# Second product of the expert units: row blocks of 128 and 48 with five half-precision matmuls, in place of two blocks of 88 with six

## The chip, the cores and the metric

The kernel runs on one core of a Trainium2 chip. The metric is the device time of one execution in microseconds (us), as a median over runs. TensorE (PE, with its weight loads PEld), VectorE (DVE), ScalarE (ACT), GpSimd (POOL) and the queue of SyncE (SP) run side by side and meet at semaphores.

## What is computed

The input is `x` of shape (4, 1024, 256). It is normalised, and two things are added to it: causal attention with 16 heads, and a mixture of experts.

```python
xn = _layernorm(x, axis=-1)
x = x + attn(xn, Wq, bq, Wk, bk, Wv, bv, Wo, bo) + ffn(xn, gate_w, w_gate, w_up, w_down, ...)

# ffn: T = 4096 tokens, H = 256, E = 16 experts, K = 4 of them for each token, I = 176
topk_w, topk_idx = jax.lax.top_k(softmax(x @ gate_w.T), K)
a = silu(x @ w_gate[e]) * (x @ w_up[e])          # for each expert e, 176 wide
y = sum over e of combine[:, e] * (a @ w_down[e])
y = y + (silu(x @ sw_gate) * (x @ sw_up)) @ sw_down   # the shared expert, 352 wide
```

The second product is `a @ w_down[e]`: 176 inner rows, 256 columns.

## The kernel before

The program has three parts. `prepare` normalises the tokens in eight steps of 512 rows, makes queries, keys and values, and splits every weight into a high and a low half-precision part. `route` picks the experts and places each token in a list by expert. `attention_and_experts` does the rest.

In `prepare`, each step loads two experts: POOL issues three transfers for each (`load_expert`, gate, up and down weights) into the stages `gu` and `dn`. ACT writes the high parts (`weights_high`, L377 and L378) once all of them have landed (semaphore `gu_in`), and DVE the low parts (`weights_low`, L487 and L490). The next load of the same stage waits for `lo_made`. The down weights stand in `dn_w` as two row blocks of IP = 88 partitions, each with a high and a low part.

After `route`, POOL scatters 128 columns of the token list to memory (L923), loads it back and then gathers token rows (L934) and adds the results (L941).

The main loop goes over 16 head groups of 20 slots, 320 slots in all. Every slot holds attention work: a piece of the row maximum (`max_piece`, L1087 and L1070 on PE into `smp`, which DVE reduces at L1285), a piece of the scores (`score_piece`, L1112), the exponentials on ACT (L1423) and the products with the values (`values`, L1131). `max_piece` of a slot waits until DVE has reduced the piece before it, as there is one `smp`. Among these slots a planner spreads 208 expert units of 128 tokens each, 64 shared and 144 routed, each cut in two halves that lie two units apart:

- the first half: for a routed unit, `turn_rows` (L1167) and `columns` (L1440); then `gate_up` (six matmuls, L1191), the tanh on ACT (`gates`, L1429) and two DVE operations (`silu_times_up`, L1324 and L1329) that write `hf`, 128 tokens by 176, in single precision;
- the second half of unit v: `turn_h(v)` turns `hf` into PSUM `hp` with two transposes of 88 columns each (L1203), ACT copies the high part (`high_part`, L1435) to `h16`, DVE takes the rest (`low_part`, L1334). `down(v - 1)` (L1218) multiplies the unit before by its weights: for each of the two row blocks, high by high, high by low and low by high, six matmuls of 256 columns into `yp`. `turn_h` of the next unit waits for `low_part` (semaphore `hl_done`), and so does `turn_rows`.

In a slot with both halves, each engine does the second half first and the first half at the slot's end. Each engine's order is written out at build time; the semaphores only delay it.

Of the kernel before, what the change touches and what calls it, by code (L numbers as in the profile page):

```python
# [33 lines left out]
def token_mixer_with_experts(nc, x, wq, bq, wk, bk, wv, bv, wo, bo,  # L34
# [9 lines left out]
    IP = I // 2  # L44
# [13 lines left out]
    assert D == 256 and N % CH == 0 and I % 2 == 0 and DK == 16  # L58
# [16 lines left out]
    with keep:  # L75
# [16 lines left out]
        dn_w = sb("dn_w", [IP, EW, 2, 2, D], F16)  # L92
# [20 lines left out]
        s.TOPK, s.HC, s.IP, s.TT, s.CH, s.NCH, s.TPC, s.HG = TOPK, HC, IP, TT, CH, NCH, TPC, HG  # L113
# [36 lines left out]
def prepare(nc, s):  # L150
# [4 lines left out]
    I, IP, HG, SH = s.I, s.IP, s.HG, s.SH  # L155
# [3 lines left out]
    with ExitStack() as ctx:  # L159
# [9 lines left out]
        dn = sb("dn_stage", [IP, EPC, 2, D])  # L169
# [105 lines left out]
        def _(pool):  # L275
# [3 lines left out]
            def load_expert(n, g, u, d):  # L279
# [3 lines left out]
                pool.dma_start(dn[:, n], d.rearrange("(c p) n -> p c n", p=IP)).then_inc(gu_in[n], 16)  # L283
# [7 lines left out]
            last = pool.memset(s.keepk[:, :], 3.0e38)  # L291
# [34 lines left out]
            def step(c, p, first, last):  # L326
# [4 lines left out]
                for n in range(EPC):  # L331
                    e = c * EPC + n
                    pool.wait_ge(lo_made, 2 * (c * EPC + n + 1))
                    load_expert(n, *(w[bass.ds(e, 1)].rearrange("o r c -> (o r) c") for w in (s.w_gate, s.w_up, s.w_down)))
# [7 lines left out]
        def expert_parts(c, n):  # L342
# [3 lines left out]
                    [one(s.dn_w[:, e, a]) for a in range(2)])  # L346

        @block.scalar
        def _(act):
# [23 lines left out]
            def weights_high(c, n):  # L373
                (gh, _), (dh, _) = expert_parts(c, n)
                done = 0 if c is None else c + 1
                act.wait_ge(gu_in[n], 48 * (done + 1))
# [53 lines left out]
        def _(dve):  # L430
# [52 lines left out]
            def weights_low(c, n):  # L483
                (gh, gl), (dh, dl) = expert_parts(c, n)
# [5 lines left out]
                dve.scalar_tensor_tensor(out=dl, in0=dn[:, n], scalar=WS, in1=dh,  # L490
# [276 lines left out]
def attention_and_experts(nc, s):  # L767
    D, N, B, H, DK, HG, NG, KT, QC, CH, TT = s.D, s.N, s.B, s.H, s.DK, s.HG, s.NG, s.KT, s.QC, s.CH, s.TT
    STK, STM, VW = s.STK, s.STM, s.VW
    E, SH, I, IP, HC, UT, TOPK, T = s.E, s.SH, s.I, s.IP, s.HC, s.UT, s.TOPK, s.T  # L770
    Qs, Ks, Vs, qk_in, v_in = s.Qs, s.Ks, s.Vs, s.qk_in, s.v_in
    assert N == 2 * CH and HG == 4 and QC == 2
    with ExitStack() as ctx:
# [20 lines left out]
        hf = sb("hf", [P, FB, I])  # L794
        h16 = sb("h16", [IP, 2, 2, 2, P], F16)
# [10 lines left out]
        hp = turn[0:IP, 2 * P:4 * P]  # L806
# [257 lines left out]
        def _(pe):  # L1064
# [85 lines left out]
            def weights_of(t, e, *ix):  # L1150
                if isinstance(e, int):
                    return t[(slice(None), e) + ix]
                return t[(slice(None), bass.ds(e, 1)) + ix].rearrange("p o i -> p (o i)")
# [23 lines left out]
            def gate_up(v):  # L1177
# [11 lines left out]
                for a, b in PASSES:  # L1189
                    for h in range(HC):  # L1190
                        last = pe.matmul(gup[:, 0:2 * I], XC[:, x % 2, a, h], weights_of(s.gu_w, e, b, h, slice(0, 2 * I)),  # L1191
# [4 lines left out]
            def turn_h(v):  # L1196
# [5 lines left out]
                for c in range(2):  # L1202
                    last = pe.transpose(hp[:, c * P:(c + 1) * P], hf[:, v % FB, c * IP:(c + 1) * IP], s.ident[:, :])  # L1203
# [3 lines left out]
            def down(v, projected):  # L1207
# [8 lines left out]
                for c in range(2):  # L1216
# [280 lines left out]
```

## Time and profile before

| | us |
|---|---|
| median of the runs | 1357.51 |
| lowest run | 1356.36 |
| the profiled execution, its own time | 1359.88 |
| span of the profiled execution, first to last instruction | 1358.3 |
| busy in the span: PE, DVE, ACT, POOL | 996.8, 857.9, 651.6, 582.1 |

The span leaves 1.6 us of the profiled execution's time outside of it, and this execution took 2.4 us more than the median. Read by stage, the span is `prepare` up to about 150 us, `route` to 175, the scatters on POOL to 343, the main loop from about 367 to 1310, and the merging of the results at the end. A busy share is an average over one stretch; whether an operation sets the time is read from the waits around it and from the chain of work that ended last.

### The profile page before, as it was taken

The numbers are of one execution on the slowest core, as the hardware profiler recorded it, in microseconds if no ns is written. First come the engines' busy times: TensorE is split into PE (matmuls) and PEld (weight loads), VectorE is DVE, ScalarE is ACT, GpSimd is POOL, SyncE is SP. The second block draws the span as 40 slices with busy tenths as digits, with TensorE's granted clock in tenths as the row PEclk, the third lists the DMA queues.
The fourth block names the chain that finished last, engine by engine and source line by source line (L and its number), as shares of the span: only waits on it lengthen the run. The fifth ranks groups of instructions, "written<-read, shape, count | busy, mean of one in ns | idle before, by whom it ended". The sixth has DMA issues, their size and how long they took to land.

```text
span 1358.3 us, 26391 instructions
## 1 busy us (share of the span) xinstructions
PE 996.8 (73%) x8630; PEld 520.6 (38%) x8630; DVE 857.9 (63%) x1787; ACT 651.6 (48%) x1219; POOL 582.1 (43%) x527
## 2 busy tenths in 40 slices
PE   2788020010299999898989989998998999989881
PEld 1555010000044444444544444454444445444441
DVE  6888741000188887886767677777767677677421
ACT  3778100000054545454566666556666655666640
POOL 6333067777300000004456656436655643566531
PEclk9888555555599999998999999999999999999986
DMA  6899440000113132323635445354535435343438
GB/s 175 272 293 281 124 148 1 1 16 19 39 51 111 49 104 75 93 57 63 110 62 115 69 99 94 58 108 67 112 58 106 91 68 92 72 80 63 76 47 153
DMA packets 102284, 128.01 MB, mean 94 GB/s; under 512 B 25513, under 2 KB 86202, under 8 KB 101650
## 3 DMA queue, kind: packets, MB, share of 16 engines
q0 software_dynamic: 41632, 60.79, 25.0%
q1 hardware_dynamic: 60530, 65.59, 16.5%
q8 instruction: 77, 1.26, 0.4%
q14 instruction: 45, 0.37, 0.1%
HBM read 72.16 MB, written 57.82 MB: 96 GB/s over the span
## 4 chain that ended last, share of the span: by engine, by line
PE 46%; DVE 12%; another core or an unknown queue 10%; issue 9%; DMA 3%; ACT 3%; POOL 1%; SPq 1%; ACTq 0%; POOLq 0%; DVEq 0%
PE gup L1191 10%; PE pvp L1131 9%; PE outs L1218 7%; DVE part L1285 7%; PE smp L1087 5%; PE turn L1203 4%; PE stp L1112 3%; PE outs L1138 3%; PE turn L1167 2%; PE smp L1070 1%; DVE probs L1357 1%; DVE sg L1324 1%; DVE hf L1329 1%; DMA rb<-rsum_d 1%
## 5 line engine op out<-in xcount | busy, mean ns | idle before, releaser
L1423 ACT ACTIVATE probs<-stp 128x1024 f32<-128x1024 f32 (+1 forms) x320 | 300.3, 938 | 426.6 <-PE stp L1112 207.6
L1285 DVE TENSOR_REDUCE part<-smp 128x2 f32<-128x256 f32 (+2 forms) x372 | 346.1, 951 | 130.0 <-remote 83.2
L934 POOL DMA_INDIRECT XG<-xrow_d,slots x144 | 147.7, 1026 | 299.8 <-DMA out<-Y 254.4
L1191 PE MATMUL gup<-gu_w,XC 128*128 (+1 forms) x1248 | 229.5, 321 | 29.5 <-issue 18.9
L1087 PE MATMUL smp<-Ks,Qs 48*128 48x128 f16 (+2 forms) x744 | 112.3, 340 | 109.7 <-DVE part L1285 88.1
L1218 PE MATMUL outs<-dn_w,h 88*128 (+1 forms) x1248 | 181.0, 276 | 0.2 <-issue 0.2
L941 POOL DMA_INDIRECT out<-Y,slots x72 | 118.1, 1640 | 142.5 <-ACT Y L1456 116.7
L1131 PE MATMUL pvp<-probs,Vs 128*32 128x512 f32 (+3 forms) x1536 | 167.9, 510 | 4.7 <-DVE probs L1357 4.0
L941 POOL DMA_INDIRECT acc_d<-Y,slots x72 | 116.8, 1622 | 124.9 <-ACT Y L1456 107.9
L1324 DVE SCALAR_TENSOR_TENSOR sg<-th,gup 128x176 f32<-128x176 f32 x208 | 70.0, 337 | 144.6 <-ACT th L1429 94.7
L1191 PEld LDWEIGHTS gup<-gu_w,XC 128*128 128x128 f16 x1248 | 115.4, 99 | 99.6 <-issue 42.6
L923 POOL DMA_INDIRECT slot_d<-entry,slot_i x128 | 124.4, 972 | 41.7 <-issue 41.7
L1218 PEld LDWEIGHTS outs<-dn_w,h 88*128 88x128 f16 x1248 | 121.2, 98 | 30.4 <-issue 4.5
L1435 ACT ACTIVATE h<-turn 88x256 f16<-88x256 f32 x208 | 78.3, 377 | 105.7 <-PE turn L1203 98.4
L1334 DVE TENSOR_TENSOR h<-turn,h 88x256 f16<-88x256 f32 x208 | 86.5, 416 | 65.2 <-ACT h L1435 57.4
L1112 PE MATMUL stp<-Qs,Ks 50*128 50x512 f16 (+3 forms) x768 | 117.3, 329 | 11.3 <-issue 6.0
L1087 PEld LDWEIGHTS smp<-Ks,Qs 48*128 48x128 f16 x744 | 28.8, 94 | 208.5 <-DVE part L1285 147.9
L1203 PE MATMUL turn<-ident,hf 128*88 128x128 f32 x416 | 86.3, 289 | 17.5 <-issue 11.1
L1357 DVE TENSOR_TENSOR probs<-probs,keepk 128x512 f32<-128x512 f32 x128 | 87.5, 683 | 4.1 <-ACT probs L1423 4.1
L1440 ACT ACTIVATE XC<-turn 128x512 f16<-128x512 f16 x144 | 85.4, 593 | 4.8 <-PE turn L1167 3.9
L1429 ACT ACTIVATE th<-gup 128x176 f32<-128x176 f32 x208 | 66.5, 320 | 42.2 <-PE gup L1191 22.9
L1456 ACT ACTIVATE Y<-outs,slots 128x256 f32<-128x256 f32 x144 | 68.0, 472 | 36.7 <-PE outs L1218 31.7
(168 smaller groups left out, 1068.8 us busy)
## 6 DMA issues: line engine op xcount, KB each, us to landing
rb<-rsum_d SPq DMA_DIRECT2D x64, 128.0 KB
Ks<-k_d SPq DMA_DIRECT2D x96, 64.0 KB
Qs<-q_d SPq DMA_DIRECT2D x96, 64.0 KB
v_d<-V SPq DMA_DIRECT2D x8, 544.0 KB, 4.6
Vs<-v_d SPq DMA_DIRECT2D x16, 272.0 KB, 3.2
acc_d<-YA SPq DMA_DIRECT2D x1, 4224.0 KB
X<-L_attn_x POOLq DMA_DIRECT2D x8, 512.0 KB, 5.1
xrow_d<-XR SPq DMA_DIRECT2D x8, 512.0 KB, 5.1
```

Of the source, the lines that this page charges most:

```text
L923: pool.indirect_dma_start(s.slot_d, bass.IndirectOffsetOnAxis(ap=s.slot_i[:, i:i + 1], axis=0), s.entry[:, i, :], None).then_inc(scattered ...
L934: pool.indirect_dma_start(XG[:, q].rearrange("p a c t -> p (a c t)"), None, s.xrow_d, bass.IndirectOffsetOnAxis(ap=slots[:, r, 0:1], axis= ...
L941: pool.indirect_dma_start((s.out, s.acc_d)[r % 2], bass.IndirectOffsetOnAxis(ap=slots[:, r, 0:1], axis=0), Y[:, r % YB], None, compute_op= ...
L1087: last = pe.matmul(banks[:, e, col:col + w], Qs[rows, buf, j, t * P:(t + 1) * P], Ks[rows, buf, j, k0:k0 + w], start=i == 0, stop=k0 + w < ...
L1112: last = pe.matmul(stp[:, e, i * w:(i + 1) * w], Ks[rows, buf, j, t * P:(t + 1) * P], Qs[rows, buf, j, q * CH + q0:(q + 1) * CH], start=i ...
L1131: last = pe.matmul(pvp[32 * h:32 * h + 32, q0:CH], Vs[:, buf, o:o + 2 * DK], probs[:, st % PB, h * w:(h + 1) * w], start=t == 0, stop=t == ...
L1191: last = pe.matmul(gup[:, 0:2 * I], XC[:, x % 2, a, h], weights_of(s.gu_w, e, b, h, slice(0, 2 * I)), start=n == 0, stop=n == 5)
L1203: last = pe.transpose(hp[:, c * P:(c + 1) * P], hf[:, v % FB, c * IP:(c + 1) * IP], s.ident[:, :])
L1218: last = pe.matmul(yp, h16[:, v % 2, a, c], weights_of(s.dn_w, e, b, c, slice(0, D)), start=begin and n == 0, stop=end and n == 5)
L1285: last = dve.tensor_reduce(part[:, g % 2, k0 // CH, :, j, t], banks[:, :, col:col + w], AX.X, ALU.max)
L1357: dve.tensor_tensor(block, block, s.keepk[:, :].rearrange("p (h k) -> p h k", h=1).broadcast_to([P, 4, P]), ALU.min).then_inc(masked, 1)
L1423: act.activation(to, of, ACT.Exp, scale=float(DK) ** -0.5 / QS ** 2).then_inc(exp_done, 1)
```

## The change

The 176 inner rows are cut into a block of 128 and a tail of 48. `dn_w` gets 128 partitions and four parts: the high and the low part of the first block, a part 2 that holds the tail's high part twice (partitions 0 to 47 and 64 to 111), and a part 3 with the tail's low part. `h16` gets three blocks: block 0 and block 2 are the high and the low part of the first 128 rows, and block 1 holds the tail's high part in partitions 0 to 47 and its low part in 64 to 111. One matmul over 112 rows of block 1 and part 2 then gives high by high and low by high at once.

What follows from it on each engine: `hf` is 256 wide with 80 columns of zeros, and both transposes load 128 columns instead of 88; `down` has five matmuls; `high_part` covers 128 partitions; `low_part` is two DVE operations of 128 columns instead of one of 256; `weights_low` has one operation more for each expert; POOL issues five transfers for each expert instead of three, and two memsets more.

```diff
-        dn_w = sb("dn_w", [IP, EW, 2, 2, D], F16)
+        dn_w = sb("dn_w", [P, EW, 4, D], F16)
...
-                pool.dma_start(dn[:, n], d.rearrange("(c p) n -> p c n", p=IP)).then_inc(gu_in[n], 16)
+                pool.dma_start(dn[:, n, 0], d[0:P, :]).then_inc(gu_in[n], 16)
+                for r in (0, P // 2):
+                    pool.dma_start(dn[r:r + IT, n, 1], d[P:I, :]).then_inc(gu_in[n], 16)
...
+            last = pool.memset(dn[:, :, 1], 0.0)
...
-                act.wait_ge(gu_in[n], 48 * (done + 1))
+                act.wait_ge(gu_in[n], 80 * (done + 1))
...
-                dve.scalar_tensor_tensor(out=dl, in0=dn[:, n], scalar=WS, in1=dh,
+                dve.scalar_tensor_tensor(out=dl, in0=dn[:, n, 0:1], scalar=WS, in1=dh,
+                                         op0=ALU.mult, op1=ALU.subtract).then_inc(lo_made, 1)
+                dve.scalar_tensor_tensor(out=tl[0:IT], in0=dn[0:IT, n, 1:2], scalar=WS, in1=th[0:IT],
...
-        hf = sb("hf", [P, FB, I])
-        h16 = sb("h16", [IP, 2, 2, 2, P], F16)
+        hf = sb("hf", [P, FB, 2 * P])
+        h16 = sb("h16", [P, 2, 3, P], F16)
...
+            pool.memset(hf[:, :, I:], 0.0).then_inc(a_const, 1)
...
+            DOWN = ((0, P, 0), (0, P, 1), (2, P, 0), (1, P // 2 + IT, 2), (1, IT, 3))
...
-                    last = pe.transpose(hp[:, c * P:(c + 1) * P], hf[:, v % FB, c * IP:(c + 1) * IP], s.ident[:, :])
+                    last = pe.transpose(hp[:, c * P:(c + 1) * P], hf[:, v % FB, c * P:(c + 1) * P], s.ident[:, :])
...
-                for c in range(2):
-                    for a, b in PASSES:
-                        last = pe.matmul(yp, h16[:, v % 2, a, c], weights_of(s.dn_w, e, b, c, slice(0, D)),
-                                         start=begin and n == 0, stop=end and n == 5)
-                        n += 1
+                for block, rows, part in DOWN:
+                    last = pe.matmul(yp, h16[0:rows, v % 2, block], weights_of(s.dn_w, e, rows, part, slice(0, D)),
+                                     start=begin and n == 0, stop=end and n == len(DOWN) - 1)
+                    n += 1
...
-                dve.tensor_tensor(h16[:, v % 2, 1].rearrange("i c t -> i (c t)"), hp,
-                                  h16[:, v % 2, 0].rearrange("i c t -> i (c t)"), ALU.subtract).then_inc(hl_done, 1)
+                dve.tensor_tensor(h16[:, v % 2, 2], hp[:, 0:P], h16[:, v % 2, 0], ALU.subtract)
+                dve.tensor_tensor(h16[P // 2:P // 2 + IT, v % 2, 1], hp[0:IT, P:2 * P], h16[0:IT, v % 2, 1],
+                                  ALU.subtract).then_inc(hl_done, 1)
...
-            dve.wait_ge(a_const, 1)
+            dve.wait_ge(a_const, 3)
```

On PE, a stretch of the first head group, with the second half of a unit and then a slot's attention work and the next unit's first half, before:

```order
L1203 MATMUL turn<-ident,hf 88x128 x2
L1218 MATMUL outs<-dn_w,h 128x256 x6
L1087 MATMUL smp<-Ks,Qs 128x512 x2
L1112 MATMUL stp<-Qs,Ks 128x128 x4
L1191 MATMUL gup<-gu_w,XC 128x352 x6
```

The same stretch after (line numbers shift by up to ten; `turn` holds `hp`, `outs` holds `yp`, `h` is `h16`):

```order
L1213 MATMUL turn<-ident,hf 128x128 x2
L1227 MATMUL outs<-dn_w,h 128x256 x5
L1093 MATMUL smp<-Ks,Qs 128x512 x2
L1118 MATMUL stp<-Qs,Ks 128x128 x4
L1201 MATMUL gup<-gu_w,XC 128x352 x6
```

Nothing moves against anything else; one matmul is gone and the transposes give 128 rows each. In POOL's order, the first two experts of `prepare` before:

```order
L281 DMA gu_stage<-L_ffn_w_gate 128x2x176
L282 DMA gu_stage<-L_ffn_w_up 128x2x176
L283 DMA dn_stage<-L_ffn_w_down 88x2x256
L281 DMA gu_stage<-L_ffn_w_gate 128x2x176
L282 DMA gu_stage<-L_ffn_w_up 128x2x176
L283 DMA dn_stage<-L_ffn_w_down 88x2x256
L277 DMA X<-L_attn_x 128x4x256
```

And after:

```order
L281 DMA gu_stage<-L_ffn_w_gate 128x2x176
L282 DMA gu_stage<-L_ffn_w_up 128x2x176
L283 DMA dn_stage<-L_ffn_w_down 128x256
L285 DMA dn_stage<-L_ffn_w_down 48x256 x2
L281 DMA gu_stage<-L_ffn_w_gate 128x2x176
L282 DMA gu_stage<-L_ffn_w_up 128x2x176
L283 DMA dn_stage<-L_ffn_w_down 128x256
L285 DMA dn_stage<-L_ffn_w_down 48x256 x2
L277 DMA X<-L_attn_x 128x4x256
```

Two transfers more stand behind each expert's third, ahead of the next expert's and of the next load of `x`.

On DVE, a stretch of the first two head groups' border, from one second half to the next slot's start, before:

```order
L1334 TENSOR_TENSOR h<-turn,h 88x256
L1342 SCALAR_TENSOR_TENSOR Y<-outs,xs 128x256
L1285 TENSOR_REDUCE part<-smp 128x2
L1324 SCALAR_TENSOR_TENSOR sg<-th,gup 128x176
L1329 SCALAR_TENSOR_TENSOR hf<-sg,gup 128x176
```

And after:

```order
L1343 TENSOR_TENSOR h<-turn,h 128x128
L1344 TENSOR_TENSOR h<-turn,h 48x128
L1352 SCALAR_TENSOR_TENSOR Y<-outs,xs 128x256
L1294 TENSOR_REDUCE part<-smp 128x2
L1333 SCALAR_TENSOR_TENSOR sg<-th,gup 128x176
L1338 SCALAR_TENSOR_TENSOR hf<-sg,gup 128x176
```

The reduction of the row maximum and the unit's two products come behind one operation more.

## Rows read from the trace of the kernel before

**Rows 1.** The page's first part: busy us, share of the span, instructions.

```profile
PE 996.8 (73%) x8630; PEld 520.6 (38%) x8630; DVE 857.9 (63%) x1787; ACT 651.6 (48%) x1219; POOL 582.1 (43%) x527
```

**Rows 2.** Two stretches of the main loop: length, busy us and instructions by engine.

```profile
420.00:600.00 180.00, 166.00 (x1501) 83.21 (x1501) 148.58 (x294) 90.63 (x163) 0.00 (x0) 1.00 0.29 82
600.00:800.00 200.00, 182.73 (x1620) 94.72 (x1620) 144.81 (x260) 119.18 (x222) 104.57 (x79) 0.97 0.47 88
```

**Rows 3.** The chain that ended last: the page's shares by engine, the view's by line.

```profile
PE 46%; DVE 12%; another core or an unknown queue 10%; issue 9%; DMA 3%; ACT 3%; POOL 1%; SPq 1%; ACTq 0%; POOLq 0%; DVEq 0%
...
by line: another core or an unknown queue 10.2%; PE gup L1191 10.1%; PE pvp L1131 9.2%; issue 9.1%; PE outs L1218 7.5%; DVE part L1285 6.5%; PE smp L1087 5.2%; PE turn L1203 3.9%; PE stp L1112 3.4%; PE outs L1138 3.1%; PE turn L1167 2.2%; P
```

**Rows 4.** Order of time in two slots: start us, us, engine, line, idle before.

```profile
806.06 0.42 PE L1203 MATMUL turn<-ident,hf 128*88 128x128 f32 x2
806.32 0.88 PE L1218 MATMUL outs<-dn_w,h 88*128 x6
...
807.74 1.29 DVE L1285 TENSOR_REDUCE part<-smp 128x2 f32<-128x256 f32 x2 [0.39 <-PE smp L1070]
...
813.14 1.22 DVE L1285 TENSOR_REDUCE part<-smp 128x2 f32<-128x1024 f32 x1
813.20 0.42 PE L1203 MATMUL turn<-ident,hf 128*88 128x128 f32 x2
813.46 0.82 PE L1218 MATMUL outs<-dn_w,h 88*128 x6
814.41 0.10 PEld L1087 LDWEIGHTS smp<-Ks,Qs 48*128 48x128 f16 x2 [0.42 <-DVE part L1285]
```

**Rows 5.** A wait from 400 to 1330 us: in total, times, longest.

```profile
PEld smp L1087 <- DVE part L1285: 78.3, 111, 3.3
```

**Rows 6.** Single lines on PE: durations in ns, least, median, most.

```profile
L1218 PEld LDWEIGHTS outs<-dn_w,h x1248: 95/96/152, 372.8 to 1315.2; 88*128 88x128 f16 x179
L1218 PE MATMUL outs<-dn_w,h x1248: 269/273/421, 372.9 to 1315.4; 88*128 x124, 88*128 88x256 f16 x55
...
L1203 PEld LDWEIGHTS turn<-ident,hf x416: 118/123/197, 354.4 to 1305.0; 128*88 128x88 f32 x139
...
L1098 PEld LDWEIGHTS smp<-ident,rmax x16: 93/94/102, 294.5 to 1252.1; 128*32 128x32 f32 x16
...
L1138 PEld LDWEIGHTS outs<-woP,OT x200: 186/190/190, 625.6 to 1330.7; 128*128 128x128 f32 x100
...
L1191 PEld LDWEIGHTS gup<-gu_w,XC x1248: 95/98/152, 302.1 to 1298.9; 128*128 128x128 f16 x179
```

**Rows 7.** DVE groups (busy us, mean ns), and four operations in a row.

```profile
L1334 DVE TENSOR_TENSOR h<-turn,h 88x256 f16<-88x256 f32 x208 | 86.5, 416 | 65.2 <-ACT h L1435 57.4
...
L477 DVE SCALAR_TENSOR_TENSOR V<-vp,bvb 128x128 f32<-128x128 f32 x64 | 14.2, 284 | 7.1 <-PE vp L575 7.0
...
113.65 0.89 DVE L477 SCALAR_TENSOR_TENSOR V<-vp,bvb 128x128 f32<-128x128 f32 x4 [0.32 <-PE vp L575]
```

**Rows 8.** Weight loads of the first and last step, and line L283.

```profile
27.98 0.71 POOL L281 DMA_DIRECT2D gu_stage<-L_ffn_w_gate  x1 [7.40 <-DVE dn_w L490]
...
29.39 0.76 POOL L283 DMA_DIRECT2D dn_stage<-L_ffn_w_down  x1
...
35.25 0.77 ACT L377 ACTIVATE gu_w<-gu_stage 128x704 f16<-128x704 f32 x1
...
138.34 0.79 ACT L377 ACTIVATE gu_w<-gu_stage 128x704 f16<-128x704 f32 x1 [2.18 <-DMA dn_stage<-L_ffn_w_down]
...
L283 POOL DMA_DIRECT2D dn_stage<-L_ffn_w_down x16: 758/762/767, 29.4 to 132.6; - x16
...
DMA to landing us min/median/max: 3.8/5.7/6.7
```

**Rows 9.** A memset and the scatters on POOL, ahead of the main loop.

```profile
175.01 0.31 POOL L918 MEMSET YA<- 128x256 f32 x1
...
L923 POOL DMA_INDIRECT slot_d<-entry,slot_i x128 | 124.4, 972 | 41.7 <-issue 41.7
```

More of the change, by code:

```diff
@@ L43, in token_mixer_with_experts @@
     HC = D // P
-    IP = I // 2
+    IT = I - P
     TT = T // P
@@ L57, in token_mixer_with_experts @@
     VW = 4 * (DK + 1)
-    assert D == 256 and N % CH == 0 and I % 2 == 0 and DK == 16
+    assert D == 256 and N % CH == 0 and 0 < IT <= 48 and DK == 16
     nc.disable_value_cache = True
@@ L154, in prepare @@
     D, E, HC, H, DK, TT, TPC, CH, NCH = s.D, s.E, s.HC, s.H, s.DK, s.TT, s.TPC, s.CH, s.NCH
-    I, IP, HG, SH = s.I, s.IP, s.HG, s.SH
+    I, IT, HG, SH = s.I, s.IT, s.HG, s.SH
     MO = D // P
@@ L168, in prepare @@
         gu = sb("gu_stage", [P, EPC, HC, 2, I])
-        dn = sb("dn_stage", [IP, EPC, 2, D])
+        dn = sb("dn_stage", [P, EPC, 2, D])
         X = sb("X", [P, 2, TPC, D])
@@ L290, in _ @@
                 pool.memset(t[:, :, :], 0.0)
-            last = pool.memset(s.keepk[:, :], 3.0e38)
+            pool.memset(s.keepk[:, :], 3.0e38)
+            last = pool.memset(dn[:, :, 1], 0.0)
             last.then_inc(const_set, 1)
@@ L345, in expert_parts @@
             return ([one(s.gu_w[:, e, a]).rearrange("p c (a i) -> p c a i", a=2) for a in range(2)],
-                    [one(s.dn_w[:, e, a]) for a in range(2)])
+                    [one(s.dn_w[:, e, 0:3:2])] + [one(s.dn_w[:, e, a:a + 1]) for a in range(4)])
         @block.scalar
@@ L483, in weights_low @@
             def weights_low(c, n):
-                (gh, gl), (dh, dl) = expert_parts(c, n)
+                (gh, gl), (_, dh, dl, th, tl) = expert_parts(c, n)
                 done = n if c is None else SH + c * EPC + n
@@ L805, in attention_and_experts @@
         xp = turn[:, 0:2 * P].bitcast(F16)
-        hp = turn[0:IP, 2 * P:4 * P]
+        hp = turn[:, 2 * P:4 * P]
         yp = outs[:, 0]
@@ L1148, in project, with weights_of @@
                 project_groups(wop, t, 0, HG).then_inc(wo_done, 1)
-            def weights_of(t, e, *ix):
+            def weights_of(t, e, rows, *ix):
                 if isinstance(e, int):
-                    return t[(slice(None), e) + ix]
-                return t[(slice(None), bass.ds(e, 1)) + ix].rearrange("p o i -> p (o i)")
+                    return t[(slice(0, rows), e) + ix]
+                return t[(slice(0, rows), bass.ds(e, 1)) + ix].rearrange("p o i -> p (o i)")
+            DOWN = ((0, P, 0), (0, P, 1), (2, P, 0), (1, P // 2 + IT, 2), (1, IT, 3))
             experts = {}
@@ L1190, in gate_up @@
                     for h in range(HC):
-                        last = pe.matmul(gup[:, 0:2 * I], XC[:, x % 2, a, h], weights_of(s.gu_w, e, b, h, slice(0, 2 * I)),
+                        last = pe.matmul(gup[:, 0:2 * I], XC[:, x % 2, a, h], weights_of(s.gu_w, e, P, b, h, slice(0, 2 * I)),
                                          start=n == 0, stop=n == 5)
@@ L1328, in silu_times_up @@
                     dve.wait_ge(hT_done, v - FB + 1)
-                dve.scalar_tensor_tensor(out=hf[:, v % FB], in0=sg[:, :], scalar=0.5 * HS / (XS * WS) ** 2,
+                dve.scalar_tensor_tensor(out=hf[:, v % FB, 0:I], in0=sg[:, :], scalar=0.5 * HS / (XS * WS) ** 2,
                                          in1=gup[:, I:2 * I], op0=ALU.mult, op1=ALU.mult).then_inc(hf_done, 1)
@@ L1434, in high_part @@
                     act.wait_ge(y_done, v - 1)
-                act.activation(h16[:, v % 2, 0].rearrange("i c t -> i (c t)"), hp, ACT.Copy).then_inc(hh_done, 1)
+                act.activation(h16[:, v % 2, 0:2].rearrange("i c t -> i (c t)"), hp, ACT.Copy).then_inc(hh_done, 1)
             def columns(r):
```

8 lines of the change are left out of this document (4 added, 4 removed).

## The prediction

> **What bounds the kernel now.** First the page's busy shares [rows 1]: PE leads with 73% of the span and DVE follows with 63%, but both are means over stages. The busy time by stretch is the second view: in the main loop PE works 166.0 of 180 us early on and 182.7 of 200 later, DVE 148.6 and 144.8 [rows 2]. So the loop, some 940 of the 1358 us, is close to PE-bound, with DVE 17 us behind in the first of these stretches. The third view is the chain of work that ended last [rows 3]: 46% of the span lies on PE, 12% on DVE, and the second product alone, line L1218, holds 7.5% or 101.9 us. Its busy time counts 208 groups of six matmuls, so a good part of them, not all, are on the chain.
>
> Two slots show both cases [rows 4]. At 806 us PE leads: the transposes and the six matmuls follow one another, and DVE stood idle ahead of its reduction for 0.39 us until PE's mask was done. A matmul less here lets everything behind it start earlier. At 813 us DVE leads: its reduction runs from 813.14 to 814.36, and PE's next max piece starts at 814.41, though the six matmuls, started at 813.46, took only 0.82. A matmul less here is spent waiting. The waits say how often that is [rows 5]: PE's weight loads for a max piece waited for that reduction 111 times in 320 slots, for 78.3 us in sum.
>
> **The matmul that goes.** Six matmuls last 0.82 us [rows 4] and a single one 0.273 in the median [rows 6], so they follow at (0.82 - 0.273) / 5 = 0.109 us. PE loses 208 x 0.109 = 22.8 us of work. Only what lies on the chain counts at first: one sixth of 101.9 us, that is **17.0 us** (156 groups' worth at 0.109).
>
> That the stationary rows grow from 88 to 128 or 112 I price at nothing: loads of 128 columns in half precision have the same length with 88 rows as with 128, 96 and 98 ns [rows 6], and they lie under the matmul ahead of them.
>
> **The wider transposes.** The moving operand stays at 128 columns; the single-precision load grows from 88 to 128 columns. That form with transposes isn't in the loop of before. From below, a load with 32 columns takes 94 ns and with 88 columns 123, so 0.52 ns for a column and 21 ns for 40 more; from above, the loads of 128 columns for the output projection, which is no transpose, take 190, so 67 ns more [rows 6]. It could also cost nothing where the load lies under earlier work. Of two loads, the second lies under the first transpose: the pair takes 0.26 us from its start to that of the next group [rows 4]. I take 21 ns once for a unit, as lines L1098 and L1203 are the same kind of operation: 156 x 0.021 = **3.3 us** back; 10.5 with 67 ns. In the Trainium skill, TensorE: Matmul & The Clock Gate, section LDWEIGHTS, a load takes its columns over 1.2 per ns, which for 40 more columns is an estimate of 33 ns; with it this term would be 5.2 us and the forecast 1.2 us later, and no row of this trace has the wider load.
>
> **The split on DVE.** One operation of 256 columns took 416 ns. Four operations of 128 columns out of PSUM in a row took 0.89 us and one alone 0.284 [rows 7], so a second one adds (0.89 - 0.284) / 3 = 0.202 and a pair takes 0.486: 70 ns more, 208 x 0.070 = 14.6 us of DVE work. Behind it in DVE's queue wait the reduction, whose end PE waits for, and the two products of the next unit; `turn_rows` and the next `turn_h` wait for its semaphore. At DVE's 12% of the chain that is **1.7 us**; the least is nothing (DVE idles 0.39 us ahead of the first reduction in rows 4), the most the whole 14.6. The Trainium skill, VectorE: DVE Perf Modes, section on the TRN2 errata, speaks against many small operations: each pays a fixed 120 cycles from PSUM, at 0.96 GHz an estimate of 125 ns. By it the chain would bear 3.1 us instead, and the forecast would be 0.9 us later; the trace's pair has 70 ns.
>
> ACT's `high_part` keeps its 256 columns and goes from 88 to 128 partitions; I price it at nothing. Even 100 ns more for each unit, 20.8 us of work, would be 0.6 us at ACT's 3% of the chain [rows 3].
>
> **What is given back in the loop.** 17.0 - 3.3 - 1.7 = 12.0 us. Where the next max piece waits for DVE, the gain ahead of it is lost, and that is the case in 111 of 320 slots; (320 - 111) / 320 = 0.65, so **7.8 us** stay.
>
> **Ahead of the loop.** POOL issues two transfers more for each of 18 experts, 0.76 us each [rows 8]. ACT waits for all of an expert's transfers. In most steps they land microseconds early, but in two they don't. In the last step ACT stood idle for 2.18 us until the down weights landed [rows 8], and nothing comes behind that step but `route`: two more issues make it 1.5 us longer. In the first step the down weights were issued at 29.39 and take 5.7 to land, so 35.1, and ACT starts at 35.25; with 1.5 more it waits 1.4, of which I count 1.0, since PE is then still at the value products. The two products' split of `weights_low` costs 18 x 0.070 = 1.3 us on a DVE that hardly idles there. POOL's memset of `hf` is like that of L918, 0.3 us [rows 9], and stands right ahead of the 128 scatters, which take 124.4 + 41.7 = 166 us in a row and set the loop's start. The memset of `dn` and the four transfers more at the very start delay POOL by some 3.6 us, which is less than the 7.40 us that it then idles until the stage is free [rows 8]. Sum: 1.5 + 1.0 + 1.3 + 0.3 = **4.1 us** later; between 0.3, if landings overlap and DVE's slack takes the rest, and 4.5.
>
> **Forecast.** -7.8 + 4.1 = -3.7 us. The profiled execution took 1359.88, so it would be 1356.2; the median of the runs is 1357.5, so **1353.8 us**.
>
> **Rival: PE sets everything.** If the chain's other links move along with PE, all 208 groups count: 208 x (0.109 - 0.021) = 18.3, less 4.1: 14.2 faster, 1343.3; with loads at no cost and only 1.5 ahead of the loop, 1336. For it speak PE's 91 to 92% in the loop, against it the 111 waits.
>
> **Rival: DVE takes the lead, slower than before.** The split stands right ahead of the reduction in slots like the one at 813 us, and there DVE already sets the pace. If PE's gain is spent in those waits altogether and the split adds its 70 ns in each of the 111 slots: 7.8 + 4.1 = 11.9 slower, 1369.4; with all 208 units, 14.6 + 4.1 = 18.7 slower, 1376.2. It decides from the point where a slot's DVE work exceeds PE's; on average that isn't reached, as PE's lead of 17 us early in the loop [rows 2] shrinks by 0.158 us for each of the 40 or so units there (208 in 940 us), about 6. Against it speaks also that later DVE is busy only 72% of the time.
>
> **Rival: the transposes eat it.** With loads 67 ns longer, 17.0 - 10.5 - 1.7 = 4.8, of which 3.1 stay, less 4.1: 1.0 slower, 1358.5. The change would then not do what it says: five matmuls instead of six, in the same PE time.
>
> **How the numbers follow.** The forecast gets 0.55, PE alone 0.20, DVE 0.13, the transposes 0.12. The range runs from 1341, which takes in most of the first rival, to 1366, which takes in the third and the near part of the second; what lies outside has about 0.17. A measurement here tells some 2% from no change, 27 us. Faster than 1330 would need more than all 22.8 us: 0.03. Slower than 1385 would need more than the second rival's most: 0.02. Within: 0.95.
>
> **What would show it.** In the profile of after: L1218's successor with 1040 matmuls in place of 1248 which follow one another at the old 0.109 us; single-precision loads of 128 columns with a median near 144 ns, and not 190; DVE pairs of about 0.49 us; ACT's last weight step waiting near 3.7 us; PE's waits for the reduction longer in sum than 78 us, by some of the 4 us given back; the first slots of the loop about 4 us later. The prediction is wrong if those waits don't grow, if the scatters start no later, or if DVE's pair costs no more than one operation.

## The result, and the profile after

| | before | after |
|---|---|---|
| median of the runs, us | 1360.42 | 1375.85 |
| profiled execution, its own time, us | 1359.88 | 1372.18 |
| span, us | 1358.3 | 1370.5 |

The ratio of after to before is 1.0118, with a 95% interval from 1.0090 to 1.0146: some 16 us slower (0.0118 x 1360), where 1353.8 was predicted and the range ended at 1366. One run of before took 2439.95 us and has no part in the ratio. The change is far from the 27 us that the prediction took for what can be told in one comparison, but the interval leaves the sign plain.

Four views of after answer to the rows of before. The page's first part, beside [rows 1], has exactly 208 matmuls less and 9.3 us less work on PE, in place of the 22.8 of the prediction; DVE has 39.6 us more, in place of 14.6:

```profile
PE 987.5 (72%) x8422; PEld 515.0 (38%) x8422; DVE 897.5 (65%) x2013; ACT 653.1 (48%) x1219; POOL 592.6 (43%) x565
```

The two stretches of [rows 2]: in the first one, DVE's busy time rose by 4.2 us and PE's fell by 5.2, so that PE idles 19.2 us in place of 14.0. The chain's shares (after) say the same: PE 47%, DVE 14% where [rows 3] had 46 and 12, and the second half of the divided low part, L1344, now stands in it by itself.

```profile
420.00:600.00 180.00, 160.82 (x1386) 78.39 (x1387) 152.76 (x332) 85.89 (x154) 0.00 (x0) 0.98 0.27 79
600.00:800.00 200.00, 179.06 (x1584) 93.65 (x1582) 151.00 (x303) 118.41 (x221) 96.72 (x74) 0.98 0.44 85
```

```profile
PE 47%; DVE 14%; another core or an unknown queue 11%; issue 9%; DMA 2%; ACT 2%; SPq 1%; POOL 0%; ACTq 0%; POOLq 0%; DVEq 0%
PE gup L1201 10%; PE pvp L1137 9%; DVE part L1294 7%; PE outs L1227 7%; PE smp L1093 5%; PE turn L1213 4%; PE stp L1118 4%; PE turn L1177 3%; PE outs L1144 3%; PE smp L1076 1%; DVE probs L1367 1%; DVE sg L1333 1%; DVE hf L1338 1%; DVE h L1344 1%
```

The waits from 400 to 1330 us, beside [rows 5] (in total, times, longest): the weight loads of the max piece wait 88.4 us for DVE's reduction in place of 78.3. The second row is new in this size: loads of the second product that were held back with nothing named, 158 of them (before: 4.5 us, 21 of them).

```profile
PEld smp L1093 <- DVE part L1294: 88.4, 116, 2.8
...
PEld outs L1227 <- issue: 34.3, 158, 0.4
```

**Where the time is lost.** From the exponentials of the second slot to those of the 81st, four head groups with the 64 shared units, after takes 240.3 us and before 230.9. From there to the last slot it is 717.1 against 714.1. Ahead of the loop it is 1.0: the first scatter starts at 177.54 in place of 176.47. The end is 1.1 shorter. So the first four groups hold 9.4 of the span's 12.2 us.

Of these differences only the 9.4 us stand out from what single executions differ by. The four groups took 240.3 and 241.3 us in the two traces with the change's low part as it is (after and the second kernel below), and 229.5 to 232.5 in the other eleven. The rest of the loop took 713.4 to 730.4 us in the thirteen traces, and the first scatter started at 176.47, 177.00 and 177.23 in the three whose work ahead of the loop is that of before. So neither the 3.0 us behind these groups nor the 1.0 ahead of the loop can be told from none.

A part of the 9.4 us goes with TensorE's clock. In these groups of after the granted clock fell from 2.4 to 1.2 GHz twice, for 3.4 us at 449.7 and at 511.1; the stretch from 420 to 600 has 0.98 above and 1.00 in [rows 2]. In the 10 us ahead of each fall PE was busy for 7.28 us, in the same stretches of before for 8.57 and 8.41. The second kernel below has the same two falls; the first and the third, without the shift, have none from 420 to 600, and three later ones without it have one, at other times. At half the clock the two falls cost at most 3.4 us together, by estimate; whether they follow from PE's idle time isn't shown.

**Where it is lost in a slot.** Single lines of after, to be read beside [rows 6, 7] (nanoseconds: least, median, most):

```profile
L1213 PEld LDWEIGHTS turn<-ident,hf x416: 137/141/230, 354.0 to 1318.1; 128*128 128x128 f32 x139
...
L1227 PEld LDWEIGHTS outs<-dn_w,h x1040: 92/97/152, 374.6 to 1328.6; 128*128 128x128 f16 x105, 112*128 112x128 f16 x35, 48*128 48x128 f16 x34
...
L1343 DVE TENSOR_TENSOR h<-turn,h x208: 228/291/293, 370.8 to 1319.5; 128x128 f16<-128x128 f32 x104
...
L1344 DVE TENSOR_TENSOR h<-turn,h x208: 283/284/286, 371.1 to 1319.8; 48x128 f16<-48x128 f32 x104
```

None of them is long for its kind. What is long lies between them, and the order of time shows it (start, us, engine, line):

```profile
483.30 0.42 PEld L1227 LDWEIGHTS outs<-dn_w,h 128*128 128x128 f16 x4
...
483.41 0.81 PE L1227 MATMUL outs<-dn_w,h 128*128 128x256 f16 x5
...
483.94 0.09 PEld L1227 LDWEIGHTS outs<-dn_w,h 48*128 48x128 f16 x1 [0.21 <-issue]
484.15 0.29 DVE L1343 TENSOR_TENSOR h<-turn,h 128x128 f16<-128x128 f32 x1
...
484.15 0.64 PE L1137 MATMUL pvp<-probs,Vs 128*32 128x256 f32 x8
484.46 0.28 DVE L1344 TENSOR_TENSOR h<-turn,h 48x128 f16<-48x128 f32 x1
484.77 0.42 DVE L1352 SCALAR_TENSOR_TENSOR Y<-outs,xs 128x256 f32<-128x256 f32 x1
```

On DVE the second half starts 0.31 us behind the first one, after its end at 484.44, and the next operation again only after the second's end at 484.74. The medians over 208 units are 304 ns from start to start, and 32 ns from the second's end to what follows at once. In before, the next operation started 79 ns ahead of L1334's end. From the start of the low part to the next operation it is thus 304 + 284 + 32 = 620 ns, where before it was 420 - 79 = 341: **0.28 us more for each unit**, not 0.07.

On PE the load of the last matmul, with 48 rows, isn't done ahead like the others: four loads take 0.42 us in a row, the first 0.11 us ahead of its matmul, and PEld was idle for 0.21 before the fifth. The five matmuls start 109, 109, 109 and 207 ns apart (medians of 208 groups), so five last as long as six did. In this slot the values' matmuls follow, 0.74 us after the group's start; in before the same two groups at the same place in the program were 0.75 apart:

```profile
477.35 0.82 PE L1218 MATMUL outs<-dn_w,h 88*128 88x256 f16 x6
478.10 0.64 PE L1131 MATMUL pvp<-probs,Vs 128*32 128x256 f32 x8
```

### The profile page after: what moved, and what is told of

Read it like the earlier page. It is cut to its first block, busy times and chain, and to the rows that moved or that the text cites. A ratio compares the mean times of both kernels' runs of the same rounds, so it can differ in the third digit from the quotient of the medians.

```text
span 1370.5 us, 26153 instructions
## 1 busy us (share of the span) xinstructions
PE 987.5 (72%) x8422; PEld 515.0 (38%) x8422; DVE 897.5 (65%) x2013; ACT 653.1 (48%) x1219; POOL 592.6 (43%) x565
## 4 chain that ended last, share of the span: by engine, by line
PE 47%; DVE 14%; another core or an unknown queue 11%; issue 9%; DMA 2%; ACT 2%; SPq 1%; POOL 0%; ACTq 0%; POOLq 0%; DVEq 0%
PE gup L1201 10%; PE pvp L1137 9%; DVE part L1294 7%; PE outs L1227 7%; PE smp L1093 5%; PE turn L1213 4%; PE stp L1118 4%; PE turn L1177 3%; PE outs L1144 3%; PE smp L1076 1%; DVE probs L1367 1%; DVE sg L1333 1%; DVE hf L1338 1%; DVE h L1344 1%
## 5 line engine op out<-in xcount | busy, mean ns | idle before, releaser
L1201 PE MATMUL gup<-gu_w,XC 128*128 (+1 forms) x1248 | 229.8, 321 | 21.8 <-issue 16.9
L1093 PE MATMUL smp<-Ks,Qs 48*128 48x128 f16 (+2 forms) x744 | 122.6, 340 | 122.0 <-issue 57.8
L947 POOL DMA_INDIRECT out<-Y,slots x72 | 114.7, 1594 | 149.8 <-ACT Y L1466 122.0
L1227 PE MATMUL outs<-dn_w,h 128*128 (+5 forms) x1040 | 174.8, 277 | 0.4
L1118 PE MATMUL stp<-Qs,Ks 50*128 50x512 f16 (+3 forms) x768 | 129.5, 330 | 14.8 <-issue 7.5
L1445 ACT ACTIVATE h<-turn 128x256 f16<-128x256 f32 x208 | 79.4, 382 | 112.1 <-PE turn L1213 101.2
L1227 PEld LDWEIGHTS outs<-dn_w,h 128*128 128x128 f16 (+2 forms) x1040 | 99.8, 97 | 58.1 <-issue 36.0
L1093 PEld LDWEIGHTS smp<-Ks,Qs 48*128 48x128 f16 x744 | 32.8, 94 | 199.5 <-DVE part L1294 114.3
L1213 PE MATMUL turn<-ident,hf 128*128 128x128 f32 x416 | 89.1, 296 | 23.0 <-issue 14.4
L1343 DVE TENSOR_TENSOR h<-turn,h 128x128 f16<-128x128 f32 x208 | 59.8, 287 | 62.4 <-ACT h L1445 56.6
L1213 PEld LDWEIGHTS turn<-ident,hf 128*128 128x128 f32 x416 | 42.7, 141 | 117.5 <-issue 107.1
L1439 ACT ACTIVATE th<-gup 128x176 f32<-128x176 f32 x208 | 66.4, 319 | 40.5 <-PE gup L1201 22.4
```

Of the source, the lines that this page charges most:

```text
L947: pool.indirect_dma_start((s.out, s.acc_d)[r % 2], bass.IndirectOffsetOnAxis(ap=slots[:, r, 0:1], axis=0), Y[:, r % YB], None, compute_op= ...
L1093: last = pe.matmul(banks[:, e, col:col + w], Qs[rows, buf, j, t * P:(t + 1) * P], Ks[rows, buf, j, k0:k0 + w], start=i == 0, stop=k0 + w < ...
L1118: last = pe.matmul(stp[:, e, i * w:(i + 1) * w], Ks[rows, buf, j, t * P:(t + 1) * P], Qs[rows, buf, j, q * CH + q0:(q + 1) * CH], start=i ...
L1227: last = pe.matmul(yp, h16[0:rows, v % 2, block], weights_of(s.dn_w, e, rows, part, slice(0, D)), start=begin and n == 0, stop=end and n = ...
```

## The theories

**Shift.** DVE's second half reads rows 0 to 47 and writes rows 64 to 111; that is why it waits for the first one's end, and the next operation for its own. In the shared groups PE waits for DVE's reduction behind it. **Tile.** The 48-row matmul makes PE run dry. Rivals: the **split** itself (two operations instead of one), the wider **transposes**, and the work **ahead of the loop**. Each kernel below undoes or adds one of these. Ratios are to the kernel before in the same session, with 95% intervals; 0.001 is 1.4 us. Its median was 1365.44 us for the first four kernels, 1367.39 for the next three and 1361.77 for the last four, so times of different sessions aren't to be compared directly.

## Shift and tile undone, one at a time and together

The first kernel is after without the shift:

```diff
+        hlow = sb("hlow", [P, P], F16)
-                dve.tensor_tensor(h16[P // 2:P // 2 + IT, v % 2, 1], hp[0:IT, P:2 * P], h16[0:IT, v % 2, 1],
+                dve.tensor_tensor(hlow[0:IT, :], hp[0:IT, P:2 * P], h16[0:IT, v % 2, 1],
```

> The changed kernel, but DVE's second operation of the low part writes the tail's low part to a tile of its own at partitions 0 to 47, which nothing reads; so the tail's low-by-high term is left out of the product (its rows in the 112-row matmul are zeros), and PE's instructions stay as they are. Theory 1 (the operation that reads at partition 0 and writes at partition 64 isn't overlapped with its neighbours on DVE): the pair and the step to the next operation take about 0.40 us in place of 0.615, DVE's busy time falls by some 30 us, and the kernel gives back most of its loss: 1360 to 1366, at 1.000 to 1.005 of before. Rival (two operations cost that much wherever they write): 1374 to 1378, pitch unchanged near 0.30. Rival (the loss is on PE, or ahead of the loop): 1372 to 1378 with a shorter pair.

Measured: 1372.02 us, ratio 1.0043 [1.0023, 1.0063]. The two halves overlap again, as its rows show; from start to start it is 207 ns, and the operation behind starts 75 ns ahead of the second's end.

```profile
480.98 0.29 DVE L1344 TENSOR_TENSOR h<-turn,h 128x128 f16<-128x128 f32 x1
481.19 0.27 DVE L1345 TENSOR_TENSOR hlow<-turn,h 48x128 f16<-48x128 f32 x1
```

The four groups of shared units take 230.4 us, as before the change. Where PE's wait for the reduction was, the waits from 400 to 620 us tell; first before, then after, then this kernel:

```profile
PEld smp L1087 <- DVE part L1285: 18.4, 27, 1.8
...
PE smp L1087 <- DVE part L1285: 6.4, 11, 1.4
```

```profile
PEld smp L1093 <- DVE part L1294: 26.3, 29, 2.2
PE smp L1093 <- DVE part L1294: 14.2, 21, 1.9
```

```profile
PEld smp L1094 <- DVE part L1295: 21.9, 30, 1.9
...
PE smp L1094 <- DVE part L1295: 9.2, 16, 1.6
```

In sum 24.8, 40.5 and 31.1 us: the shift makes PE wait 9.4 us more here, about as much as these groups lose. The second kernel is after with a last matmul over 112 rows, the weights' part 3 filled to match:

```diff
-            DOWN = ((0, P, 0), (0, P, 1), (2, P, 0), (1, P // 2 + IT, 2), (1, IT, 3))
+            DOWN = ((0, P, 0), (0, P, 1), (2, P, 0), (1, P // 2 + IT, 2), (1, P // 2 + IT, 3))
```

> The changed kernel, but its fifth matmul runs over 112 rows instead of 48 (the low weights of the tail are made in all partitions, so it adds the low-by-low term); DVE's low part stays shifted. Theory 2 (the matmul of 48 rows makes PE drain ahead of its weight load, 0.207 us in place of 0.109, so that five matmuls last as long as six did): the five follow at 0.109, PE's weight loads of the second product no longer sit idle 0.2 us in each group, and 3 to 8 us come back, mostly behind the first four head groups: 1368 to 1373. Rival (the 48 rows cost nothing, since PE has to drain once anyway ahead of the 48-row max piece): 1375 to 1378.

Measured: 1378.79, 1.0094 [1.0072, 1.0116]. The matmuls start 113 ns apart at the most, not 207, and the shared groups still take 241.3 us. Of the 3 to 8 us that were to come back, 3.3 show against after (0.0024), which the intervals don't tell from none. The third kernel has both edits.

> Both edits together: the tail's low part unshifted and unread (its low-by-high term left out), and the fifth matmul over 112 rows. What then remains of the change is five matmuls at full pace, transposes of 128 columns, a DVE pair without a shift and the longer weight loads. Theories 1 and 2 together: faster than before, 1350 to 1357, as the prediction had it. If only theory 1 holds: as with the first edit alone, 1360 to 1366. Rival (DVE's pair or the front eat PE's gain anyway): 1358 to 1364.

Measured: 1366.40, 1.0010 [0.9985, 1.0036]. From the second kernel to this one only the shift goes, and with it 0.0084; from the first one only the short tile, and with it 0.0033. Against after itself, from another session, the two are worth 0.0075 and 0.0024. So the shift costs 10 to 11 us, clear of the intervals, and the tile 3 to 5, which they hardly tell from none. The forecast for both edits together, 1350 to 1357, was missed: without shift and tile the change is as slow as before, not faster. What is left of it is taken apart below.

Why the tile costs so little, with 0.1 us in 208 groups, is seen in what follows a group. The values follow 56 times, and there the group's start to theirs is 0.64 us in this kernel and 0.74 in after:

```profile
475.94 0.71 PE L1228 MATMUL outs<-dn_w,h 128*128 128x256 f16 x5
476.58 0.64 PE L1138 MATMUL pvp<-probs,Vs 128*32 128x256 f32 x8
```

In 148 groups it is the scores or their maximum that follow, on 48 to 50 rows. In before they started 205 ns after the last matmul; behind the short tile they start 6 ns after it. The stop then seems only moved ahead by one matmul: in groups that wait for nothing else, the fourth matmul behind starts 0.71 us after the group's start in after and in this kernel alike, and 0.82 in before. What is lost is 56 x 0.103 = 5.8 us of PE time.

## The split alone, and a matmul less alone

The kernel before, with its low part in two operations of 128 columns, both from rows 0 on:

```diff
-                dve.tensor_tensor(h16[:, v % 2, 1].rearrange("i c t -> i (c t)"), hp,
-                                  h16[:, v % 2, 0].rearrange("i c t -> i (c t)"), ALU.subtract).then_inc(hl_done, 1)
+                dve.tensor_tensor(h16[:, v % 2, 1, 0], hp[:, 0:P], h16[:, v % 2, 0, 0], ALU.subtract)
+                dve.tensor_tensor(h16[:, v % 2, 1, 1], hp[:, P:2 * P], h16[:, v % 2, 0, 1],
+                                  ALU.subtract).then_inc(hl_done, 1)
```

> The kernel before, with the low part as two DVE operations of 128 columns over the same 88 partitions in place of one of 256; nothing else changes. Theory 1: only the split's own 0.07 us for each unit, 14.6 us of DVE work, of which 1 to 5 us show: 1361 to 1365. Rival (splitting alone is the cost): 1370 to 1376, with a pitch of 0.30 between the two.

Measured: 1370.45, 1.0042 [1.0023, 1.0061]; 207 ns from start to start. The price that the prediction had for a pair (0.202) is right, but of 14.6 us of DVE work 5.7 come through (3.1 to 8.3 by the interval), not 1.7. The kernel before without its sixth matmul:

```diff
-                    for a, b in PASSES:
+                    for a, b in PASSES[:3 - c]:
```

> The kernel before without the last of its six matmuls (the second block's low-by-high term is left out), nothing else changed: the first term of the prediction by itself. The prediction's rows: one sixth of 101.9 us, 17.0 us, of which 0.65 stay, 11 us: 0.992 of before. Theory after the first runs (the waits give back more): 3 to 7 us, 0.995 to 0.998. If every unit counts: 22.8 us, 0.983.

Measured: 1358.49, 0.9928 [0.9902, 0.9954], 9.8 us. The prediction's term, 17.0 x 0.65 = 11.0, is inside the interval; the 3 to 7 us that the runs so far had suggested were too few.

## Five matmuls without the split

After with one unshifted operation for the whole low part and both tail matmuls over 112 rows (`h16` has four blocks):

```diff
-            DOWN = ((0, P, 0), (0, P, 1), (2, P, 0), (1, P // 2 + IT, 2), (1, IT, 3))
+            DOWN = ((0, P, 0), (0, P, 1), (2, P, 0), (1, P // 2 + IT, 2), (3, P // 2 + IT, 2))
...
-                dve.tensor_tensor(h16[:, v % 2, 2], hp[:, 0:P], h16[:, v % 2, 0], ALU.subtract)
-                dve.tensor_tensor(h16[P // 2:P // 2 + IT, v % 2, 1], hp[0:IT, P:2 * P], h16[0:IT, v % 2, 1],
-                                  ALU.subtract).then_inc(hl_done, 1)
+                dve.tensor_tensor(h16[:, v % 2, 2:4].rearrange("i c t -> i (c t)"), hp,
+                                  h16[:, v % 2, 0:2].rearrange("i c t -> i (c t)"), ALU.subtract).then_inc(hl_done, 1)
```

> The change with nothing added on DVE: one operation of 256 columns makes both low parts, unshifted, as before; part 2 of the down weights holds the tail's high part at partitions 0 to 47 and its low part at 64 to 111, and serves both tail matmuls over 112 rows. The rows 64 to 111 of the activations are zeros, so the tail's high-by-low term is left out. Left of the change: five matmuls at full pace, transposes of 128 columns, the longer weight loads. Theory (PE's matmul is worth about as much as both edits together showed beyond the split alone, some 0.4 %): 0.995 to 0.998 of before. The prediction's own terms without the split, (17.0 - 3.3) x 0.65 - 4.1 = 4.8 us: 0.9965. Rival (PE's saving is given back in the waits altogether): 1.000 or above.

Measured: 1364.97, 0.9995 [0.9973, 1.0017]. Against 0.9928 this plan gives back most of what a matmul less gains, if not all, and its forecast of 0.995 to 0.998 was missed.

Some of that is lost ahead of the loop, where this kernel differs from after. Its last weight operation for each expert (L496, on DVE) reads and writes rows 64 to 111, while the operations around it start at row 0. It starts 449 ns after the one ahead, where after's L495, on rows 0 to 47, starts 336 after it (medians of 18), and what follows at once starts 31 ns after its end, not 75 ahead of it. The first scatter comes at 180.01 us, and at 179.22 in the next kernel, which has this operation too; in after it comes at 177.54. This also says what the hold goes by: L496 reads and writes the same rows, so it isn't the distance between its input and its output, but the change of rows from one operation to the next.

For the plan to be whole, the tail's columns of `hf` must stand there twice ahead of the transposes; a kernel in which ACT copies them:

```diff
-                pe.wait_ge(hf_done, v + 1)
+                pe.wait_ge(twice, v + 1)
...
+            def tail_twice(v):
+                act.wait_ge(hf_done, v + 1)
+                act.activation(hf[:, v % FB, P + P // 2:P + P // 2 + IT], hf[:, v % FB, P:P + IT],
+                               ACT.Copy).then_inc(twice, 1)
```

> The same, complete: ACT copies the 48 tail columns of the activations to columns 192 to 239 ahead of the transposes (208 operations of 48 columns, ahead of the next unit's tanh), so that the rows 64 to 111 hold the tail again and every term is there. No DVE operation more than before, no shift, no short matmul. Theory: ACT, busy 48 % and on 3 % of the chain, takes it for up to 2 us: 0.996 to 1.000 of before, the first form of this change that isn't slower. Rival (the copy stands ahead of the tanh, whose end DVE and PE wait for, and costs its 0.2 us in many of 208 units): 1.004 to 1.015.

Measured: 1375.07, 1.0057 [1.0035, 1.0079], so the forecast of at most 1.000 was missed and its rival came. The copy brings a wait that after doesn't have: PE's transposes wait for it, from 400 to 1330 us as follows. In the plan before this one they waited for DVE's `hf` instead, for 11.0 us. How much of the price is this wait, and how much the copy's place ahead of the tanh, stays open.

```profile
PEld turn L1214 <- ACT hf L1449: 22.6, 42, 1.5
```

## Where the gain of the plan without the split went

Four kernels take the rest apart, all from the kernel before: its transposes of 128 columns, then ACT's and DVE's operations over 128 rows as well, then five matmuls on top of these; and, by itself, five transfers for each expert.

```diff
-                    last = pe.transpose(hp[:, c * P:(c + 1) * P], hf[:, v % FB, c * IP:(c + 1) * IP], s.ident[:, :])
+                    last = pe.transpose(hpw[:, c * P:(c + 1) * P], hf[:, v % FB, c * IP:c * IP + P], s.ident[:, :])
```

> Edit: the kernel before, with both transposes of a unit loading 128 columns instead of 88 (hf 216 wide, zeros at the end); six matmuls, one operation on VectorE, 88 rows used. Open is where some 9 us of the gain of a matmul less (ratio 0.9928) went in the kernel with five matmuls and an unshifted, undivided low part (0.9995). Theory 'wider loads': each load takes some 18 ns more, 208 x 0.018 = 3.7 us at most, so a ratio of 1.0015 to 1.003. Rival 'the transposes eat it': a weight load that no longer lies under other work costs more than its own length, 9 us, 1.0065. Rival 'not there': 0.999 to 1.001.

Measured: 1362.36, 1.0016 [0.9994, 1.0038]. The load has 141 ns in the median, 18 more than with 88 columns.

```diff
-        h16 = sb("h16", [IP, 2, 2, 2, P], F16)
+        h16 = sb("h16", [P, 2, 2, 2, P], F16)
...
-        hp = hpw[0:IP]
+        hp = hpw
```

> Edit: as the kernel before with wider transposes, and in addition the high part on ScalarE and the low part on VectorE work on 128 rows instead of 88 (the matmuls use 88). Theory 'rows are free' (as the prediction priced them): the same ratio as with the wider transposes alone, within 0.001, ScalarE's copy near 380 ns and VectorE's operation near 416. Rival 'rows cost': 3 us or more beyond it, 0.002 and up, with a longer operation to be seen on one of the two engines.

Measured: 1363.06, 1.0016 [0.9993, 1.0039], so rows are free to within this measurement, as in its groups (busy, mean ns), which have 4 ns more than with 88 rows:

```profile
L1336 DVE TENSOR_TENSOR h<-turn,h 128x256 f16<-128x256 f32 x208 | 87.4, 420 | 67.2 <-ACT h L1437 59.3 <-issue 6.7
L1437 ACT ACTIVATE h<-turn 128x256 f16<-128x256 f32 x208 | 79.3, 381 | 108.5 <-PE turn L1205 103.0 <-issue 5.5
```

The kernel before with its down weights in three transfers:

```diff
-                pool.dma_start(dn[:, n], d.rearrange("(c p) n -> p c n", p=IP)).then_inc(gu_in[n], 16)
+                pool.dma_start(dn[:, n, 0], d[0:IP, :]).then_inc(gu_in[n], 16)
+                for r in (0, 40):
+                    rows = 40 if r == 0 else 48
+                    pool.dma_start(dn[r:r + rows, n, 1], d[IP + r:IP + r + rows, :]).then_inc(gu_in[n], 16)
```

> Edit: the kernel before, with five transfers for each expert in the preparation instead of three (the down weights in three pieces), nothing else. The prediction counted 1.5 us in the last step and 1.0 in the first, ratio 1.0018, with the main loop's first slot 2.5 us later. Theory from the changed kernel's trace, where the loop began 1.0 us later: 1.0 us, 1.0007. Rival: the transfers are the missing 9 us, 1.0065.

Measured: 1363.74, 1.0021 [0.9997, 1.0046]. In its trace the scatters start no later, at 174.94 us where before has 176.47, so a delay by the transfers isn't shown. Its last wait for the weights is 2.68 us in place of 2.18, and after's is 2.91:

```profile
137.50 0.79 ACT L380 ACTIVATE gu_w<-gu_stage 128x704 f16<-128x704 f32 x1 [2.68 <-DMA dn_stage<-L_ffn_w_down]
```

```profile
140.12 0.79 ACT L380 ACTIVATE gu_w<-gu_stage 128x704 f16<-128x704 f32 x1 [2.91 <-DMA dn_stage<-L_ffn_w_down]
```

The wide kernel with five of its six matmuls:

> Edit: the kernel with wider transposes and 128 rows, and five matmuls instead of six for each unit (the second block's low part times the weights' high part is left out). It is the five-matmul plan without the short tile, the shift, the split and the extra transfers. If the terms add up: the ratio of a matmul less (0.9928) plus what the wider transposes and the rows cost in the runs beside it, 0.994 to 0.996 by the theory 'wider loads'. Rival: the gain depends on the loads (PE's next work waits for them once a matmul less covers them), 0.999 to 1.001 as in the kernel with five matmuls over 128 and 112 rows.

Measured: 1357.33, 0.9958 [0.9928, 0.9988]. The gain survives the wider loads. What the plan without the split has over this kernel are the transfers and memsets ahead of the loop, the weight operation on rows 64 to 111 and the tail's 112 rows. The difference, 0.0037 or 5.0 us, isn't larger than the two intervals allow; in the two traces the first scatter comes 2.9 us later in that plan (180.01 against 177.15).

The sum over all edits, in us of 1360, against what each term of the prediction left after its factor of 0.65:

| edit | predicted | measured alone |
|---|---|---|
| a matmul less | -11.0 | -9.8 |
| transposes of 128 columns | 2.1 | 2.2, not told from none |
| low part split | 1.1 | 5.7 |
| its second half shifted | none | 10.2 to 11.4 |
| last matmul on 48 rows | none | 3.3 to 4.5, hardly told from none |
| ahead of the loop | 4.1 | 2.9 (five transfers), not told from none |
| sum | -3.7 | 14.5 to 16.9 |

The change as a whole measured 16.0. The intervals of the single terms are some 3 us to either side, so that the sum agrees is support, not proof, that nothing else matters. The kernel with both edits checks a part of it: -9.8 + 2.2 + 5.7 + 2.9 = 1.0 us, and 1.4 was measured. No kernel that computes the whole reference was faster than before.

## Why the prediction was wrong

**The split on DVE is the step that failed**, in its price and in its share. The price of 70 ns came from L477 in [rows 7], four operations that all read and write from the first row on; for operations of that kind it holds, 207 ns from start to start. The changed one writes from row 64 on, between operations that write from row 0 on, and nothing in [rows 7] does that; the prediction gave no bound for it. With it the term is 0.28 us for a unit, 208 x 0.28 = 58 us of DVE time, and the pair that was looked for at 0.49 us lasts 0.59. The Trainium skill, VectorE: DVE Perf Modes, section "Two Vector instructions with no wait between them", has an instruction wait until every earlier one has finished if its output starts in another group of 32 rows than the last output did. The trace agrees at both borders: L1344 is held behind L1343, and what comes next, back at row 0, is held behind L1344. The 120 cycles that the prediction cited from the errata section of the same page of the Trainium skill, 125 ns by estimate, are more than the 70 ns of the unshifted pair and far less than the shifted one costs.

The share was taken as DVE's 12% of the chain. Of the split's 14.6 us of work 5.7 came through, 39% (21 to 57% by the interval), and of the shift's 208 x 0.21 = 44 us some 25%. For the shift the place is seen: in the shared groups PE idles for DVE's reduction in slot after slot, and work ahead of that reduction in DVE's queue is paid in large part (64 x 0.21 = 13 us, against the 10 that these groups lose, of which up to 3.4 may be the clock's). For the split alone these groups take 232.5 us, 1.5 more than before, so where the rest of its 5.7 us is lost stays open. The chain's share says how much of the time a stage holds, not how much an added operation ahead of such a wait costs.

**The rows of the stationary operand, priced at nothing**, held from 88 to 128 and 112, and failed for 48, by 0.1 us for a group. [Rows 4] of before even show two loads with 48 rows in 0.10 us; what they don't show is how long after the matmul in front such a load can start. The prediction's test, 1040 matmuls at the old 0.109, came out as four gaps in each group, of which three have it in the median and the fourth has 0.207. The Trainium skill, TensorEngine Tiling (Array Packing), section Key Properties, says that a change of the tiling mode drains the engine. If a matmul on 48 rows behind ones on more is such a change, which no run here shows by itself, the 207 ns ahead of it and the 6 ns from it to a following one of 48 rows agree with that.

**The matmul that goes and what is given back** was right in size: 11.0 predicted, 9.8 measured by itself. By the sum of the terms it is still there in after, under larger ones. **The wider transposes** were right in size: 141 ns where near 144 was expected, and what they cost can't be told from none. The rule of the Trainium skill, TensorE: Matmul & The Clock Gate, section LDWEIGHTS, gave 33 ns more by estimate, which would have made it 156; the trace has 18 more. **ACT's rows at no cost** were right, 382 against 377 ns. **Ahead of the loop** was too large by the trace: the 48-row transfers took POOL 0.54 us each and the 128-row one 0.58, in place of 0.76 each, ACT's last wait is 2.91 and not 3.7, and the first scatter starts 1.1 us later, no more than it differs between traces; the memset of `hf` is there with 0.29.

**The second rival was the one that came true**, at 0.13: slower, with DVE ahead of PE's reduction waits, at most 1376.2, and 1375.85 was measured. Its place is right, its price is not: it took 70 ns for each of 208 units and all of PE's gain as lost, and the time came from 0.28 us for each, in part on the path, with most of PE's gain kept by the sum of the terms. That its 1376.2 lies next to the measured time is luck. The point from which it was to decide, a slot's DVE work above PE's, was never reached on average (152.8 against 160.8 us busy in the first stretch); it isn't needed, as the two wait for each other in turn within a slot.

None of the three signs that were to show the prediction wrong appeared: the waits grew to 88.4 us, the scatters of after start later, and the pair costs more than one operation. No sign was set for how much more it costs, and that was the step that failed.

## What to carry to other kernels

Before an operation on DVE is divided or moved to other rows, look where its neighbours start: an operation that starts at row 64 between ones that start at row 0 cost two stops here, some 0.2 us, and its own duration (284 against 273 ns) hardly shows it. A matmul on 48 rows among ones on 112 or 128 isn't a cheaper one of the same kind; look at what runs in front of and behind it. And to price work on the second engine, count the slots in which the first one waits for what is queued behind it, not its share of the chain.

## What the runs showed that was not expected

- A DVE operation of 128 columns from rows 0 to 47 of PSUM lasted 273 ns written to rows 0 to 47 and 284 written to rows 64 to 111, but in the second case it started 304 instead of 207 ns after the one ahead, and the operation behind it 32 ns after its end instead of 75 ahead of it.
- A 48-row matmul behind 112-row ones started 207 ns after the last one, where a 112-row one took 113. Behind it, other matmuls of 48 rows started after 6 ns, but their pairs, which in before began 3 ns apart, then began 66 ns apart with 128 moving columns and 113 with more, so that by the fourth nothing was gained or lost.
- Transposing loads in single precision took 94 ns with 32 columns, 123 with 88 and 141 with 128, while a load of 128 columns for a plain product took 190.
